# Two units of a gated recurrence inside the last round of attention, row statistics placed earlier, weight pieces placed later, a negated reciprocal

**Trace summary.** How to read it: one execution, slowest core, us unless ns; L and a number is a source line. 1 busy time by engine, 2 the same in 40 slices (tenths; PEclk the granted TensorE clock), 3 DMA queues, 4 the chain that set the end, 5 groups by cost and what they waited for, 6 DMA issues and landing times. The chain is left out here.

```text
span 1343.7 us, 34595 instructions
## 1 busy us (share of the span) xinstructions
PE 1223.0 (91%) x14200; PEld 980.4 (73%) x14200; DVE 879.4 (65%) x2075; ACT 637.4 (47%) x1193; POOL 330.5 (25%) x311
## 2 busy tenths in 40 slices
PE   4479999999998888559999999999999999999995
PEld 2347676766665433249999999999988888888883
DVE  4978788788874199977666666666655555555552
ACT  2167777777776499822333333333323333333331
POOL 1565444445452189910000000000000000000000
PEclk9699999999998799889999999999999999999995
DMA  9212121221214200019999999999900000000000
GB/s 351 94 49 96 48 93 52 65 80 50 95 49 137 101 0 0 0 56 386 396 394 366 367 366 362 369 364 367 356 5 19 11 19 11 19 10 19 11 19 18
DMA packets 82508, 190.41 MB, mean 142 GB/s; under 512 B 4144, under 2 KB 15536, under 8 KB 82096
## 3 DMA queue, kind: packets, MB, share of 16 engines
q1 hardware_dynamic: 82352, 188.21, 38.7%
HBM read 162.76 MB, written 25.17 MB: 140 GB/s over the span
## 5 line engine op out<-in xcount | busy, mean ns | idle before, releaser
L1147 ACT ACTIVATE g<-ph,b 128x256 f32<-128x256 f32 x256 | 121.3, 474 | 255.5 <-PE ph L1336 255.5
L554 DVE TENSOR_REDUCE mx<-pR 128x4 f32<-128x1024 f32 x128 | 156.4, 1225 | 61.9 <-PE pR L712 60.5
L1553 DVE STREAM_TRANSPOSE preT<-pr 128x64 f32<-128x64 f32 x256 | 63.9, 250 | 164.3 <-PE pr L1448 163.6
L1528 ACT ACTIVATE hs<-preT 128x32 f32<-128x32 f32 x256 | 58.8, 230 | 211.0 <-DVE preT L1553 211.0
L1256 DVE CAST ghi<-g 128x256 fp32r<-128x256 f32 x256 | 74.8, 292 | 124.9 <-ACT g L1147 124.7
L1334 PE MATMUL ph<-xhi,w 128*128 128x256 f32 x512 | 146.1, 285 | 6.2 <-DMA w<-weight_halves 6.2
L1352 PE MATMUL py<-ghi,w 128*128 128x256 f32 x512 | 145.9, 285 | 0.5 <-DVE glo L1258 0.5
L1336 PE MATMUL ph<-xhi,w 128*128 128x256 f32 x512 | 145.9, 285 | 0.0
L1335 PE MATMUL ph<-xlo,w 128*128 128x256 f32 x512 | 145.9, 285 | 0.0
L1353 PE MATMUL py<-glo,w 128*128 128x256 f32 x512 | 145.4, 284 | 0.0
L1354 PE MATMUL py<-ghi,w 128*128 128x256 f32 x512 | 145.3, 284 | 0.0
(11 more groups left out here) (202 smaller groups left out, 2860.4 us busy)
## 6 DMA issues: line engine op xcount, KB each, us to landing
w<-weight_halves SPq DMA_DIRECT2D x132, 1024.0 KB, 8.0
weight_halves<-wparts SPq DMA_DIRECT2D x40, 512.0 KB, 4.0
modw<-in_ew SPq DMA_DIRECT2D x32, 256.0 KB, 4.4
xn<-in_x_tok SPq DMA_DIRECT2D x4, 1024.0 KB, 12.1
XT<-in_x_dm SPq DMA_DIRECT2D x2, 2048.0 KB, 13.8
out_dm<-raw SPq DMA_DIRECT2D x16, 256.0 KB, 2.0
modw<-in_sw SPq DMA_DIRECT2D x8, 256.0 KB, 4.6
raw<-in_sw SPq DMA_DIRECT2D x2, 1024.0 KB, 7.7
```

Of the source, the lines that this page charges most:

```text
L554: nc.vector.reduce_max(mx[:, :, 2 * j:2 * j + 2].rearrange("p t s -> p s t"), pR[k][:].rearrange("p s (t k) -> p s t k", t=TC), AX.X).then ...
L1147: nc.scalar.activation(g[:, t % RING], ph[t % RING][:, 0:T], ACT.Gelu_apprx_tanh, bias=b1[:, n, f:f + 1]).then_inc(gelu_done, 1)
```

**Old kernel.**

| | us |
|---|---|
| time, median of 3 runs (1343.85 to 1345.87) | 1344.94 |
| the profiled execution's own time | 1345.54 |
| its span | 1343.7 |
| the last full round's successor (batch 15's weights) begins on TensorE | 425.73 |
| the recurrence's first product | 456.07 |
| one unit of the recurrence, from product to product (505.61 to 512.22) | 6.61 |
| the experts begin | 578.9 |

**Computes.**

```python
x = x + attention(x, ...)     # layernorm, modulation, 16 heads of 16, softmax, w_out, gate
x = x + recurrence(x, ...)    # below
x = x + experts(x, ...)       # gated top 2 of 4 experts, and one shared
x = x + tanh_rnn(x, ...)      # 256 steps in sequence

# recurrence
f = sigmoid(x @ W_f.T + b_f); i = sigmoid(x @ W_i.T + b_i)
total = f + i + 1e-8
f, i = f / total, i / total
new = i * (x @ W_h.T + b_h)
log_cum = cumsum(log(f + 1e-8), axis=1)
hidden = cumsum(exp(log_cum[:, -1:] - padded(log_cum)[:, :-1]) * new, axis=1) + exp(log_cum) * h0
```

**Patch.**

1. Attention's rounds end one earlier; a function last() writes the rest out on each engine (batch 15's weights, the outputs of batches 14 and 15) with two PSUM banks, and the recurrence, now four generators in the same block, is stepped between its parts. Units 0 and 1 are early; they use the third bank and the bank pA, and SBUF room of xn and sq.
2. In last() the projection of batch 14 stands behind the last scores, and the raw weights of the shared expert are loaded once all values are done, into the room of probs.
3. The row statistics of batches 4 to 11 move to the start of round -3 and those of 12 to 15 to the start of round -2.
4. No weight pieces are split in rounds -3 to -1; rounds 0 to 9 split three, 10 to 14 two.
5. The recurrence's addition of 1e-8 to i (tile ie) is dropped; Ln adds it by its bias and the refinement by its scalar. The reciprocal is kept negated, which turns an add into a subtraction at the end.

```diff
+LAST = [(B - 1, "scores", 0), (B - 1, "scores", 1), (B - 1, "scores", 2), (B - 1, "scores", 3), (B - 1, "norm_rows", 0),
+        (B - 1, "scores", 4), (B - 1, "scores", 5), (B - 1, "scores", 6), (B - 1, "out_rows", 0), (B - 1, "scores", 7),
+        (B - 1, "project", 0), (B, "norm_rows", 0), (B, "out_rows", 0), (B, "project", 0)]
...
+        def pieces_to(r):
+            return max(0, 2 * (r + 1) + min(r + 1, 10))
-        ROUNDS = range(-3, B + 1)
+        ROUNDS = range(-3, B - 1)
...
-                for n in range(2 * (r + 3), 2 * (r + 4)):
+                for n in range(pieces_to(r - 1), pieces_to(r)):
                     store_piece(sp, n)
                     if n + 2 < PIECES:
                         load_piece(sp, n + 2)
...
-                for n in range(2 * (r + 3), 2 * (r + 4)):
+                for n in range(pieces_to(r - 1), pieces_to(r)):
                     split_piece(pool, n)
                 if has(r, 3):
                     rotate(r + 3)
...
+            def last():                       # ScalarE
+                r, rec = B - 1, rec_act(act)
+                exponential(r, 0)
+                exponential(r, 1)
+                save(r - 1, QUADS - 1)
+                next(rec)
+                exponential(r, 2)
+                exponential(r, 3)
+                save(r, 0)
+                exponential(r, 4)
+                next(rec)
+                exponential(r, 5)
+                save(r, 1)
+                exponential(r, 6)
+                copy_oT(r)
+                exponential(r, 7)
+                save(r, 2)
+                next(rec)
+                next(rec)
+                save(r, 3)
+                next(rec)
+                copy_oT(r + 1)
+                for _ in rec:
+                    pass
...
             def one(r, par):                  # VectorE
+                if r == -3:
+                    normalise(1)
+                    dve.wait_ge(x_in[1], 16)
+                    dve.wait_ge(x_in[2], 16)
+                    token_norms(4, 12)
+                if r == -2:
+                    dve.wait_ge(x_in[3], 16)
+                    token_norms(12, 16)
...
-                if has(r, 4):
+                if r > -3 and has(r, 4):
                     normalise(r + 4)
...
-                if r == -3:
-                    for q in range(1, 4):
-                        dve.wait_ge(x_in[q], 16)
-                        token_norms(4 * q, 4 * q + 4)
...
+            def last():                       # VectorE
+                r, rec = B - 1, rec_dve(dve)
+                divide(r)
+                next(rec)
+                next(rec)
+                next(rec)
+                add_projection(r)
+                next(rec)
+                divide(r + 1)
+                next(rec)
+                next(rec)
+                add_projection(r + 1)
+                for _ in rec:
+                    pass
...
+            def last():                       # TensorE
+                r, rec = B - 1, rec_pe(pe)
+                weights(r, 0)
+                next(rec)
+                weights(r, 1)
+                values(r - 1, QUADS - 1)
+                next(rec)
+                weights(r, 2)
+                weights(r, 3)
+                rows_of_o(r)
+                weighted(r, 0)
+                weights(r, 4)
+                next(rec)
+                weights(r, 5)
+                weighted(r, 1)
+                weights(r, 6)
+                out_rows(r)
+                weights(r, 7)
+                weighted(r, 2)
+                project(r)
+                weighted(r, 3)
+                next(rec)
+                next(rec)
+                rows_of_o(r + 1)
+                next(rec)
+                out_rows(r + 1)
+                project(r + 1)
+                for _ in rec:
+                    pass
...
+    def gates_of(act):                        # the recurrence on ScalarE
+        def open_gates(n):
...
+            nc.scalar.activation(ig[:, q], bank(n, 1), ACT.Sigmoid, bias=vec("b_i", u, u + 1)).then_inc(gates, 1)
+            act.wait_ge(f_products, n + 1)
+            nc.scalar.activation(fg[:, q], bank(n, 0), ACT.Sigmoid, bias=vec("b_f", u, u + 1)).then_inc(gates, 1)
-                nc.scalar.activation(ie[:, q], ig[:, q], ACT.Identity, bias=eps8[:, 0:1]).then_inc(gates, 1)
+            nc.scalar.preload_act_table_set("natural_log_exp_and_others")
+        def seed(n):
...
+            nc.scalar.activation(bank(n, 1), total[:, q], ACT.Ln, bias=eps8[:, 0:1]).then_inc(log_ready, 1)
...
+            if n > 0:
                 nc.scalar.preload_act_table_set("sigmoid_and_others")
...
+        for n in range(UNITS):
+            open_gates(n)
+            yield
+            seed(n)
+            yield
+            if n == 0:
+                add_eps(0)
+                yield
+            if n >= 2:
+                add_eps(n - 1)
+        add_eps(UNITS - 1)
...
+        for n in range(E):                    # the recurrence on VectorE, E = 2
+            invert(n)
+            yield
+            new_info(n)
+            yield
+            if n == E - 1:
+                invert(E)
+            scans(n)
+            yield
+        dve.wait_ge(free[1], TOTAL_FILLS[1])
+        nc.vector.memset(late_zeros, 0.0).then_inc(constants, 1)
+        dve.wait_ge(constants, 3)
+        for n in range(E, UNITS):
+            new_info(n)
+            if n + 1 < UNITS:
+                invert(n + 1)
+            scans(n)
```

More of the change, by code:

```diff
@@ L73, with place_fills, bank_of @@
          ("qk_rows", 0, 2), ("qk_rows", 1, 2), ("scores", 7, 0)]
-PLACE = {f[:2]: n for n, f in enumerate(FILLS)}
 ROT_BANKS = 3
 QUADS = HEADS // 4
[L79 to L85, removed]
+LAST = [(B - 1, "scores", 0), (B - 1, "scores", 1), (B - 1, "scores", 2), (B - 1, "scores", 3), (B - 1, "norm_rows", 0),
+        (B - 1, "scores", 4), (B - 1, "scores", 5), (B - 1, "scores", 6), (B - 1, "out_rows", 0), (B - 1, "scores", 7),
+        (B - 1, "project", 0), (B, "norm_rows", 0), (B, "out_rows", 0), (B, "project", 0)]
+FILLED = {}
+def place_fills():
+    count = [0] * ROT_BANKS
+    for r in range(-3, B - 1):
+        for n, (kind, j, ahead) in enumerate(FILLS):
+            if 0 <= r + ahead < B:
+                k = n % ROT_BANKS
+                FILLED[r, kind, j] = k, count[k]
+                count[k] += 1
+    for n, key in enumerate(LAST):
+        FILLED[key] = n % 2, count[n % 2]
+        count[n % 2] += 1
+    return count
+TOTAL_FILLS = place_fills()
+def bank_of(r, kind, j=0):
+    return FILLED[r, kind, j][0]
 def fills_before(r, kind, j=0):
-    n = PLACE[kind, j]
-    return sum(fills_in(q, n % ROT_BANKS) for q in range(-3, r)) + fills_in(r, n % ROT_BANKS, n)
+    return FILLED[r, kind, j][1]
 def build(nc, x_tok, x_dm, small_in, mod_w, w_qkv, w_out, w_fih, ew1, ew2, sw1, sw2, wx, wh, out):
@@ L124, in build @@
         shared_in = sem(hold, "shared_in")
+        raw = sb(hold, "raw", [P, 2 * DC * F])
+        raw1 = raw[:, 0:DC * F].rearrange("p (c n) -> p c n", c=DC)
+        raw2 = raw[:, DC * F:2 * DC * F].rearrange("p (c n) -> p c n", c=FC)
         attention(nc, locals())
-        raw1 = sb(hold, "raw1", [P, DC, F])
-        raw2 = sb(hold, "raw2", [P, FC, D])
-        recurrence(nc, locals())
         experts(nc, locals())
@@ L259, in attention @@
         block = st.enter_context(nc.Block())
+        rec_pe, rec_act, rec_pool, rec_dve = recurrence(nc, env, locals())
         @block.sync
@@ L345, in _ @@
                 one(r, r % 2)
+            for _ in rec_pool(pool):
+                pass
         @block.scalar
@@ L424, in exponential, with copy_oT @@
                     act.wait_ge(pv_done, before)
-                k = bank_of("scores", j)
+                k = bank_of(r, "scores", j)
                 nc.scalar.activation(probs[:, j % 4], pR[k][:], ACT.Exp, scale=HD ** -0.5).then_inc(free[k], 1)
+            def copy_oT(r):
+                await_full(act, r, "out_rows")
+                k = bank_of(r, "out_rows")
+                nc.scalar.copy(oT[:].rearrange("p c t -> p (c t)"), pR[k][:, 0]).then_inc(free[k], 1)
             def one(r, par):
@@ L558, in negated_maxima @@
                 for q in range(ROT_BANKS):
[L559 removed]
+                    await_read(dve, r, "scores_max", max(i for i in range(HP) if bank_of(r, "scores_max", i) == q))
                 if r + 1 > 0:
@@ L704, in rows_of_qk @@
                 ins.then_inc(done, 1)
-            def one(r, par):
[L707 to L778, removed]
-                    if has(r, 1):
-                        if j % 4 == 0:
-                            for i in range(j // 2, j // 2 + 2):
-                                await_read(pe, r - 1 if i < 2 else r, "qk_rows", i)
-                        scores_max(j)
-                def weights(j):
-                    if has(r, 0):
-                        if j == 0:
-                            pe.wait_ge(max_moved, 32 * (r + 1))
-                            pe.wait_ge(v_ready, r + 1)
```

(243 more changed lines are left out.)

231 lines of the change are left out of this document (51 added, 180 removed).

**Predicted.** Where the change acts, the prediction took the kernel to be bound by chains through four engines, not one busy engine. Gains 14.5 - 4 + 9 + 4 = 23.5 us gave 1321.5 us, between 1311 and 1332.

**Outcome.** Change in run time: -1.2%.

| | us | ratio to before |
|---|---|---|
| before, median | 1344.95 | |
| after, median of 4 (1327.98 to 1329.37) | 1328.18 | 0.9876 [0.9863, 0.989] |
| after, profiled execution and its span | 1329.37, 1327.6 | |

A forecast was written before the change was run, and what follows sets the result against it.

The forecast's parts named there:

- Start: Before the first row-maximum products: two thirds of VectorE's row statistics fit its idle gap, QT copy near 47.5, 14.5 us less.
- Weight pieces: Ten rounds splitting three pieces: the third delays GpSimd's rotation, costing about 0.4 us per round, 4 us back.
- Last round: Last round and recurrence: projection ends about 6 us later, third unit's pn near 476 instead of 485.0, 9 us less.
- Reciprocal: Recurrence units: without ie, ScalarE gives back most of GpSimd's 0.31 us wait, 13 times, 4 us less.

**Why the prediction was right in its direction and 7 us too high in its gain.**

The forecast was 1321.5 us, between 1311 and 1332; measured are 1328.18. The gain was put at 23.5 us and is 16.8.

**The main cause.** The row statistics: VectorE computed those of twelve batches in one piece, while the first attention products waited for a copy (QT) that stood behind them. Eight of the twelve now fill a gap in which VectorE was idle. That edit alone takes the kernel before from 1344.87 to 1334.26 us, 10.6 us less; its trace shows 7.5 us of that at the start. The woven recurrence, the largest part of the diff, is not needed for the rest: with it left out, and the statistics, the weight pieces and the reciprocal kept, the kernel takes 1328.27 us, ratio 0.9869 [0.9845, 0.9893], which cannot be told from the whole change's 0.9876 [0.9863, 0.989].

**Start, forecast -14.5 us.** The QT copy moved by 14.2 us (62.06 to 47.84), as worked out. What was missing is a term for TensorE's clock behind it: the projection of the round before the first attention round took 6.11 us, mostly at 1.2 GHz, where the kernel before had 3.70 at 2.4 GHz in its profiled execution. With 1.1 us more ahead of the projection that is 3.5 us, and over the stretch up to round 0, 10.7 us are left. In the traces of all five kernels with the early statistics this projection took 5.16 to 6.25 us; of the three with the old order two had 3.70, and the third, whose start has the same code as before, 6.08. So the lower clock goes mostly with the early order, but not with it alone.

**Weight pieces, forecast +4.** Ten rounds were to lose 0.4 us each, since GpSimd's rotation of the q and k rows stands behind the third piece and ScalarE waits for its result. The wait is there, but in four rounds, with 4.1 us in all, and the next round or two win most of it back; the rounds lose 1.9 us. The pieces' other side was left out of the sum as a term of its own: with the pieces alone moved, the kernel took 1340.59 us, 4.3 us less, and its QT copy came 3.3 us sooner, since fewer small operations of the statistics stand beside GpSimd's.

**Last round, forecast -9. This is the step that failed.** The walk of the new order had the second unit's gates hold up the last projection by 6 us, the third unit's inverse stand ahead of the scans, and the third unit's new values (its operation pn) come 9 us sooner. The projection did end later, 39.6 us behind batch 15's row maxima in place of 32.2. But against those maxima the third unit's pn came 4.2 us sooner, not 9, and part of that is luck of the trace of before: two other kernels with the old code there had it 2.7 and 3.2 us sooner as well. Two things were not read. First, GpSimd's queue: the second unit's normalisation, ready at 448.3, stands behind the sum of the third unit's gates and runs at 458.81, and VectorE is idle for 10.9 us. Second, the scans of that unit, all of whose inputs lie in SBUF, then run beside GpSimd and take 8.1 us in place of 3.9. With three queues put in the other order (normalise the second unit, make its 1e-8 operand and scan it before touching the third) and nothing else changed, the kernel took 1323.54 us, ratio 0.9833 [0.9803, 0.9862], and that stretch fell by 6.5 us, to 10.6 us less than before: the forecast 9 was there once the queues let it through. Nor is the weaving itself worth much as it stands: with the steps taken out of the last round the kernel took 1329.87 us, ratio 0.9877 [0.9857, 0.9897].

**Reciprocal, forecast -4.** GpSimd's wait of 0.31 us was to fall away in 13 units. The unit fell from 6.61 to 6.41 us, 0.20 and not 0.31, as VectorE is then busy in 9.8 of 10 us and little is left to win. Behind the third unit that gives 2.5 us.

**Sum as measured in the traces:** -10.7 + 1.9 - 6.7 (4.2 before the third unit's pn, 2.5 behind it) - 0.6 = -16.1, the difference of the spans. The forecast put the gains of the start, the last round and the reciprocal too high by 3.8, 4.8 and 1.5 us and the loss by the pieces too high by 2.1; that this last error takes some of the others back is luck.

What stays open: how much of the gain between batch 15's maxima and the experts belongs to the reciprocal and how much to chance. The kernels with the old code there measured 153.2, 153.5 and 156.3 us, so the woven kernel's 149.7 is 3.5 to 6.7 less. The two-block kernels with the reciprocal had 147.3 and 149.0. That weaving in the order as it is wins nothing over two blocks is shown within these 2 to 3 us, not finer.

**What to carry to other kernels.**

When two pipelines are merged into one block, write down each engine's queue at the seam and check, for every operation, what the one ahead of it waits for: here a 1.3 us operation that was ready stood for 10.5 us behind one of the next unit. Look for independent preparatory work in front of the first critical hand-over and move it into a gap of the same engine; here that was a small edit, and it paid the most (10.6 us by itself). And try the small parts of a large change without the large one before keeping its complexity.

**What the runs showed of the hardware that was not expected.**

Scans with both inputs in SBUF slow down beside GpSimd, and those with one input in PSUM do not. Pairs of scans took 1.27, 1.25 and 1.36 us with all in SBUF and GpSimd idle; 2.44, 3.29 and 2.32 with all in SBUF and GpSimd busy, GpSimd's own operations growing from 1.26 to 1.65; and 1.27, 1.24 and 1.36 with one input in PSUM and GpSimd busy, as in this line of the changed kernel's recurrence:

```profile
L1139 DVE TENSOR_TENSOR_SCAN xn<-xn,pR 128x256 f32<-128x256 f32 x20 | 12.4, 661 | 0.0
```

The Trainium skill, page "SBUF — State Buffer", section "Who interferes with whom", says that a VectorE instruction with two SBUF inputs contends with a GpSimd instruction that reads SBUF. These traces agree, for scans too: 2.44 us for a pair beside GpSimd and 1.27 us without it.

TensorE's clock in the first 80 us differs between executions of the same code: the projection of round -1 took 3.70 us in one kernel and 6.08 in another whose code is the same up to there, and round 0 began 4 us later. The kernel before spread from 1341.92 to 1350.17 us over 11 executions. The stretch from batch 15's maxima to the experts took 156.3 and 153.5 us in two kernels with the same code there; up to the end of the last projection the mean granted clock was 0.72 in the one and 0.79 in the other. A difference of 2 to 3 us here is settled by the times of a few executions as little as by the stretches of one trace; it takes an event in the trace that tells the two explanations apart.
